# The first block of an eight-core transformer kernel: a first task's indices spread within SBUF, and another order of its transfers

### Which function is being tuned?

```python
def _ghost_linear(x, idx, lut):
    w = lut[idx]                      # idx: 688 x 256 (gate, up), 256 x 688 (down), values 0..15
    return jnp.einsum('bsh,oh->bso', x, w)
gate = _ghost_linear(x, gate_idx, lut)
up = _ghost_linear(x, up_idx, lut)
h = silu(gate) * up
return _ghost_linear(h, down_idx, lut)
...
x = x + attention(layernorm(x), wq, wk, wv, wo)   # its first norm and q, k, v projection: first block
x = x + experts(layernorm(x), ...)
x = x + delta_attention(layernorm(x), ...)
x = x + lut_ffn(layernorm(x), lut, gate_idx, up_idx, down_idx)
```

### What does the change do?

Task 0 has no scratch store: once VectorE has rounded its indices, sixteen transfers from SBUF to SBUF spread them, eight issued by SyncE and eight by ScalarE. The loads of the projection's weights are issued before anything that waits. VectorE, not ScalarE, rounds task 1. SyncE issues the index loads of tasks 1, then 2 and 3, and so on, ahead of the copies. The causal table is no longer among the loads that the projection waits for: it is loaded on its own and cast behind task 3. ScalarE rounds one task further ahead, and splits keys in another place in its order.

```diff
+        def spread_first(queue, quads):
+            queue.wait_ge(raw_ready, 1)
+            a, b = tasks[0]["raw"]
+            n = b - a
+            for q in quads:
+                for g in range(QUADS):
+                    queue.dma_start(index_bf[ROWS * q:ROWS * (q + 1), 0, g * n:(g + 1) * n],
+                                    raw_bf[ROWS * g:ROWS * (g + 1), a:b]).then_inc(index_copied[0], 16)
...
             def _(act):
                 act.dma_start(x[:, :, :], x_in).then_inc(x_loaded, 16)
                 act.dma_start(C["ident"], C["ident_in"]).then_inc(ident_loaded, 16)
+                for dst, src in qkv_loads:
+                    act.dma_start(dst, src).then_inc(qkv_loaded, 16)
...
-                store_index(0)
-                for dst, src in qkv_loads:
-                    act.dma_start(dst, src).then_inc(qkv_loaded, 16)
-                round_index(1)
+                spread_first(act, range(2, QUADS))
                 store_index(1)
+                act.dma_start(C["causal"], C["causal_in"]).then_inc(causal_loaded, 16)
                 norm_copy(act, w, banks[0], xnT_psum, xnT_ready)
                 for c in range(2, 4):
                     round_index(c)
                     store_index(c)
+                split.keys(act, 0)
                 for c in range(n_tasks):
-                    if c and c + 3 < n_tasks:
-                        round_index(c + 3)
-                        store_index(c + 3)
-                    if c < 3:
-                        split.keys(act, c)
+                    if c + 4 < n_tasks:
+                        round_index(c + 4)
+                        store_index(c + 4)
                     store_weights(c)
+                    if c < 2:
+                        split.keys(act, c + 1)
...
             def _(sp):
                 load_index(0)
+                load_index(1)
...
                 sp.dma_start(values[:, :], C["lut_values_in"]).then_inc(values_loaded, 16)
-                load_index(1)
-                for c in range(n_tasks):
+                spread_first(sp, range(2))
+                load_index(2)
+                load_index(3)
+                copy_index(1)
+                load_index(4)
+                copy_index(2)
+                load_index(5)
+                load_index(6)
+                for c in range(3, n_tasks):
                     copy_index(c)
-                    if c + 2 < n_tasks:
-                        load_index(c + 2)
...
             def _(dve):
                 norm_apply(dve, x, w, rstd_ready, xn_ready)
+                dve.wait_ge(index_loaded[1], 16 * len(tasks[1]["loads"]))
+                second = slice(*tasks[1]["raw"])
+                dve.tensor_copy(raw_bf[:, second], index[:, second]).then_inc(raw_ready, 1)
...
                 dve.wait_ge(qkv_loaded, 16 * len(qkv_loads))
-                dve.wait_ge(ident_loaded, 16)
-                dve.tensor_copy(C["ident_bf"], C["ident"])
-                dve.tensor_copy(C["causal_bf"], C["causal"])
...
+                    if c == 3:
+                        dve.wait_ge(ident_loaded, 16)
+                        dve.tensor_copy(C["ident_bf"], C["ident"])
+                        dve.wait_ge(causal_loaded, 16)
+                        dve.tensor_copy(C["causal_bf"], C["causal"])
...
-        weight("qkv", "causal", [P], io["causal"])
+        C["causal"], C["causal_in"] = sb("causal", [P, P])[:, :], io["causal"]
```

More of the change, by code:

```diff
@@ L148, in start @@
         raw_ready, lut_mm, weights_ready = sem("raw_ready"), sem("lut_mm"), sem("lut_weights_ready")
-        index_stored = [sem(f"index_stored_{c}") for c in range(n_tasks)]
+        index_stored = [None] + [sem(f"index_stored_{c}") for c in range(1, n_tasks)]
+        causal_loaded = sem("causal_loaded")
         index_copied = [sem(f"index_copied_{c}") for c in range(n_tasks)]
         split = Split(ar, sem)
+        def spread_first(queue, quads):
[6 more added lines that the diff above has]
+                                    raw_bf[ROWS * g:ROWS * (g + 1), a:b]).then_inc(index_copied[0], 16)
         with nc.Block() as block:
@@ L266, in one_hots @@
                     width = tasks[c]["width"]
-                    dve.wait_ge(index_copied[c], 16 * QUADS)
+                    dve.wait_ge(index_copied[c], 16 * QUADS * (1 if c else QUADS))
                     for v in range(PASSES):
```

### Where does the old version spend its time?

How to read it: one execution, slowest core, us unless ns; L and a number is a source line. 1 busy time by engine, 2 the same in 40 slices (tenths; PEclk the granted TensorE clock), 3 DMA queues, 4 the chain that set the end, 5 groups by cost and what they waited for, 6 DMA issues and landing times. The chain is left out here.

```text
span 574.4 us, 10855 instructions; the slowest of 8 cores (568.3 to 574.4 us)
## 1 busy us (share of the span) xinstructions
PE 462.5 (81%) x3696; PEld 350.2 (61%) x3696; DVE 416.3 (72%) x1197; ACT 320.4 (56%) x954; POOL 116.6 (20%) x127
## 2 busy tenths in 40 slices
PE   2575897796877789998887976958699899999777
PEld 1354675695562367686665755956585577767555
DVE  2775795684689868888776966857799678887421
ACT  1232893483862548776556943628732668775411
POOL 3000200670210012432400005812100122242100
PEclk9999899696987969999987996979989899999979
DMA  7783788000010300000000000000200200000000
GB/s 172 173 187 85 229 246 281 26 1 1 5 48 0 74 1 1 2 19 2 2 0 1 2 2 1 0 2 4 47 0 38 55 2 1 2 2 2 1 0 18
DMA packets 29846, 24.92 MB, mean 43 GB/s; under 512 B 17440, under 2 KB 28000, under 8 KB 29024
## 3 DMA queue, kind: packets, MB, share of 16 engines
q1 hardware_dynamic: 27408, 22.33, 15.1%
q10 hardware_dynamic: 2384, 1.90, 1.1%
HBM read 21.23 MB, written 3.00 MB: 42 GB/s over the span
## 5 line engine op out<-in xcount | busy, mean ns | idle before, releaser
L1249 POOL TENSOR_TENSOR work<-work,neg_half 128x4 f32<-128x4 f32 x16 | 16.5, 1031 | 112.2 <-DVE work L1994 112.2
L1354 PE MATMUL bank<-g_w,work 128*128 128x512 f32 x56 | 30.9, 692 | 10.1 <-DVE work L1904 4.6
L1904 DVE TENSOR_TENSOR work<-work 128x110 f32<-128x110 f32 (+20 forms) x236 | 38.5, 241 | 0.1
L250 PE MATMUL bank<-lut_one_hot,lut_diag 128*32 128x344 bf16 (+1 forms) x648 | 25.0, 308 | 14.2 <-DVE lut_one_hot L273 14.2
L1471 PE MATMUL bank<-o_w,work 128*128 128x256 f32 x128 | 32.2, 397 | 2.3 <-ACT work L1692 2.3
L1752 DVE SCALAR_TENSOR_TENSOR work<-bank,conv_w,work 128x253 f32<-128x253 f32 (+2 forms) x72 | 29.3, 474 | 6.1 <-ACT work L1569 6.0
L273 DVE TENSOR_SCALAR lut_one_hot<-lut_index_bf,lut_values 128x2752 bf16<-128x2752 bf16 (+1 forms) x28 | 22.1, 853 | 15.4 <-DMA lut_index_bf<-scratch_index 15.4
L250 PEld LDWEIGHTS bank<-lut_one_hot,lut_diag 128*32 128x32 bf16 x648 | 18.8, 100 | 21.2 <-issue 16.0
L1752 DVE SCALAR_TENSOR_TENSOR work<-psum_scores,conv_w,work 128x253 f32<-128x253 f32 (+2 forms) x72 | 29.1, 474 | 3.3 <-ACT work L1569 3.3
L349 PE MATMUL psum_scores<-ident,work 128*128 128x128 f32 x28 | 7.7, 411 | 27.9 <-DVE work L340 27.9
L1218 POOL TENSOR_TENSOR work<-work 128x512 f32<-128x512 f32 x16 | 21.5, 1341 | 41.8 <-ACT work L1612 41.8
(11 more groups left out here) (278 smaller groups left out, 1299.6 us busy)
## 6 DMA issues: line engine op xcount, KB each, us to landing
qkv_w<-in_qkv_wT SPq DMA_DIRECT2D x1, 3072.0 KB, 23.9
lut_index_bf<-scratch_index SPq DMA_DIRECT2D x16, 172.0 KB, 4.6
gate_up<-in_gate_up SPq DMA_DIRECT2D x1, 2304.0 KB, 12.5
g_w<-in_g_wT SPq DMA_DIRECT2D x1, 2048.0 KB, 26.1
o_w<-in_o_wT SPq DMA_DIRECT2D x1, 2048.0 KB, 15.6
lut_index_bf<-scratch_index SPq DMA_DIRECT2D x12, 128.0 KB, 3.8
down<-in_down SPq DMA_DIRECT2D x1, 1152.0 KB, 18.6
work<-scratch_kk SPq DMA_DIRECT2D x8, 128.0 KB, 2.6
```

The source lines that it names most:

```text
L250: mm = pe.matmul(out, diag[:, v, part, :], hot[:, (PASSES * c + v) % HOTS, a:b], start=(v == 0 and part == 0), stop=(v == PASSES - 1 and p ...
L1249: pool.tensor_tensor(rms, rms_b, C["neg_half"][:, 0:DREP], ALU.pow).then_inc(rms_ready, 1)
L1354: mm = pe.matmul(gate_bank[n], w["xnT"][:, k, chunk(c)], C["g_w"][:, k, g * 512:(g + 1) * 512], start=(k == 0), stop=(k == KD - 1))
L1904: dve.tensor_tensor(out, a, b, op).then_inc(inv_part[part], 1)
```

### What were the times without the change?

| What | Value |
|---|---|
| Median of three runs | 577.95 us |
| The profiled execution's own time | 576.09 us |
| Its span, slowest core (core 2) | 574.4 us (cores: 568.3 to 574.4) |
| Busy, whole span | PE 81%, DVE 72%, ACT 56%, POOL 20% |
| First instruction of attention (POOL memset, SP weight loads) | 57.62 us |
| `one_hots` comparisons on DVE, all seven tasks | 22.1 us busy, 15.4 us idle ahead of them |
| `expand` matmuls on PE, all seven tasks | 25.0 us busy, 14.2 us idle ahead of them |

### What did the forecast say?

The prediction took VectorE, idling only for index copies, to pace the first block. Its terms, 5.2 - 1 - 1 + 6.5 - 0.5 = 9.2 us saved, gave 568.5 us, range 564.5 to 573.

### Faster or slower?

The kernel now needs 1.0% less time.

The changed kernel took 572.08 us (median of six runs, 570.82 to 574.76) against 578.91 us for the kernel before (six runs); the ratio is 0.9898, 95% interval 0.9873 to 0.9924, so about 5.9 us of 578.9 were saved. Measured again on another occasion, with the kernel before at 580.14 us, the same kernel gave 0.9928 (0.9900 to 0.9957), 4.2 us. Times are medians over all runs, while ratios, and the savings worked out from them, leave out runs that a slower state of the chip disturbed. The time lies within 2% of before, as held likeliest, and inside the range, but near its upper end: the sum had come to 9.2 us. The second ratio, applied to the 577.95 us of before, gives 573.8 us, just above the range.

A forecast was written before the change was run, and what follows sets the result against it.

The forecast's parts named there:

- as held likeliest: Whole kernel: time within 2% of before, given a chance of 0.73.
- What bounds the block: First block: VectorE sets the pace, idling only for index copies, 15.4 us in all, 8.0 of it ahead of task 0.
- Task 0 starts 5.2 us sooner, at 12.5 us: Task 0's sixteen pieces: issued until 9 us at about 0.45 us each, last landing at 12.5 us instead of 17.7.
- The rotation waits 1 us for the projection: Rotation of the second tile: projection at 12 to 17.5 us, behind ScalarE's ten transfers, costs about 1 us.
- The copy of task 1 costs 1 us of waiting: Ahead of task 1: its copy competes with index loads, roughly 4.1 MB ending near 21 us, another 1 us of waiting.
- The extra cast for task 1 costs 0.5 us: First block: the extra cast for task 1 costs 0.5 us.
- The 7.4 us of waits between tasks nearly vanish, 6.5 us kept: Between tasks: later loads no longer stand behind copies, so the 7.4 us nearly vanish; 6.5 us counted as gain.
- some 218 GB/s is the DMA engines' full rate: DMA engines in the first block: busy share 0.81 at 177 GB/s, so some 218 GB/s is full.
- The end of the block follows VectorE at the same distance: End of the first block, behind VectorE's last one-hot: the prediction's sum had no term for this distance.
- The later stages keep what the first block gains: Stages behind the first block: they start sooner with their own loads and should keep the 9.2 us.
- The rival: Task 0's pieces land after 20 us, old waits stay, about 580 us; no own chance, slower by over 2% 0.02.

### Why was the prediction wrong in size?

The main cause of the outcome is this. The change saves time in two ways that overlap: task 0 starts sooner without its store and copy through HBM, and the index loads of later tasks are issued before SyncE stands waiting for stores (the load of task 4 at 16.5 us instead of 24.4; SyncE's waits for stores 11.0 us instead of 24.7; medians of eight cores). It saved 5.9 us in a first measurement and 4.2 us in a second, not the 9.2 forecast, because the DMA engines were already busy 0.78 to 0.85 of the time up to 40 us, and the copies of tasks 2, 3 and 5 still came too late. Task 2 shows it best: its load stands behind the pieces of task 0 (issued at 11.2 us, before at 10.9), its store then needs 6 us, in the traffic of the transfers that now run beside it, until the copy can follow, and so the copy is issued at 22.9 us, before at 22.3. With everything of the change kept and half of each copy left out, the copy of task 2 followed its store after 3.3 us, at 19.9 us, VectorE no longer idled for a copy on any core, attention began at 48.9 us where the full kernel on the same chip began it at 54.0 us, and the ratio was 0.9834 against 0.9928. Fixed delays in that chain, with the order of issue unchanged, would have kept the waits.

- **What bounds the block: right.** VectorE's idling for index transfers was named as the thing to shorten. It fell from 14.2 us (6.8 ahead of task 0 and 7.4 ahead of the others, medians of eight cores) to 4.1 us, 6.6 us in the second measurement, and attention began 5.4 or 3.4 us earlier. (Attention's first transfer at 57.62 us was taken as the time when the last results leave ScalarE; that was 56.77 us, and the barrier lies between.)
- **Task 0 starts 5.2 us sooner, at 12.5 us: this size was wrong.** On the slowest core of each trace it did (17.71 to 12.75 us), but those are different cores, so the match is luck; by medians it was 16.9 to 14.2, 2.7 us, and 3.4 us in the second measurement. SyncE took 5.4 us to issue its eight pieces and ScalarE 5.1 us, not 3.6: one took 0.61 us, while 0.45 us is about what a copy from HBM takes to issue (0.43 us before, median).
- **The rotation waits 1 us for the projection: right in size.** The median over the cores was 1.2 us, and 0.9 us in the second measurement; on the slowest core it was 2.3 us. There ScalarE ends its issues at 12.06 us and then loads its function table (1.28 us) before the copy that feeds the projection, which so starts at 14.13 us. With VectorE making that copy the projection started about 1 us earlier (median) and the kernel's ratio was 0.9889, no different from the changed kernel's. VectorE then waited 2.7 us for the copy of task 2, so the projection did not set the end.
- **The copy of task 1 costs 1 us of waiting: too much.** The median wait was zero, since the rotation ended later than that copy.
- **The extra cast for task 1 costs 0.5 us: not seen.** It took 0.51 us on VectorE at 8.40 us, ahead of a point at which VectorE waited 1.7 us for task 0's pieces in any case.
- **The 7.4 us of waits between tasks nearly vanish, 6.5 us kept: this step failed.** 2.4 us stayed in the first measurement and 5.1 us in the second, so 5.0 and 2.3 us were gained. The reason given, that the later loads no longer stand behind copies, holds in part for tasks 3 to 6, whose loads each have one or two copies fewer ahead of them, and not for task 2, whose load moved from behind a copy to behind eight pieces. The forecast had also estimated that some 218 GB/s is the DMA engines' full rate for this traffic, but used it for task 1 alone; for tasks 2 to 6 it reasoned only from the order of issue. A task of 688 columns passes the engines three times, with 344 KB (load), 172 KB (store) and 688 KB (copies), and these passages lengthen when others run beside them: from the issue of task 2's store to that of its copy it took 3.9 us before and with the spread alone, 6.0 and 6.1 us with the whole change, 3.3 us with half of each copy left out (differences of medians over the cores). A copy's landing rose from 4.2 us to 4.5 and 5.3, and fell to 3.1 with half the bytes.
- **The end of the block follows VectorE at the same distance: a term that was missing.** From the last one-hot to the start of attention it took 2.8 us before and 3.9 us after (medians; 3.6 in the second measurement). TensorE's last expansion ended 1.3 us behind VectorE before and 2.4 us after: where VectorE hardly pauses ahead of the last tasks, TensorE has no time to catch up.
- **The later stages keep what the first block gains: right.** 5.4 us at the start of attention and 5.9 us in the time; 3.4 and 4.2 us in the second measurement.
- **The rival, pieces that land after 20 us so that the old waits stay and the time is 580 us: not seen.** The pieces landed 2.3 us after their issue (median, slowest core). What was right in it is that loaded DMA engines can eat a gain, but it was a later store and copy that they held up.

Put together by medians, the first measurement is 2.7 for task 0, less 1.2 for the rotation, plus 5.0 for the waits, less 1.1 at the end: 5.4 us, which is what attention gained. The second is 3.4 - 0.9 + 2.3 - 0.8 = 4.0 us where attention gained 3.4; medians need not add up exactly.

How much is due to which part: with task 0 sent through HBM as before and all else changed, the kernel saved 4.0 us (0.9931); with the spread alone and the old order of loads it saved 3.0 us (0.9948). The changed kernel saved 5.9 and 4.2 us, so the parts seem to overlap. With the index loads of tasks 2 and 3 moved ahead of SyncE's pieces, and the same bytes, the ratio was 0.9857: task 0 starts 2.3 us later, but task 1 only 1.5 us later, and the load of task 2 is issued at 5.1 us and its copy at 19.7, no longer late (median wait zero). So the missing gain is a matter of which bytes go first as well as of how many there are. What stays open is how much of the 0.9898 against 0.9928 is chance, and thus the share of the spread: 0.2 to 1.9 us by the ratios, but their intervals overlap, so neither nothing nor some 4 us is excluded.

The Trainium skill, "DMA: Bandwidth & Descriptors", section "Issuing engines are not separate DMA queues", says that transfers begun by different engines run on the same 16 DMA engines and interleave, and that several issuing engines save sequencer time only. The traces agree: with 688 KB of loads ahead of SyncE's pieces, ScalarE's eight pieces, on another queue, landed in 5.1 us (median) instead of 2.3.

### What carries over to other kernels?

When transfers are moved earlier, add up the bytes due by each deadline and hold them against the rate at which the DMA engines are already busy, for every deadline and not only the first: an order of issue adds no rate, it only chooses whose bytes go first. Then follow each transfer's place in its queue before and after, as a reordering that helps most of them can leave one where it was, and that one may set the pace. Early bytes spent on a first task with slack behind it, as task 0 here, may be worth more to a later one. And read before and after on the same cores or as medians over all cores, as the slowest core changes between executions and its timeline can show twice the gain (here 5.0 us where the median was 2.7).

### What did the runs show of the hardware that was not expected?

Here a transfer of 43 KB from SBUF to SBUF took longer to issue than a copy of 172 KB from HBM to SBUF, 0.61 us against 0.43 (medians). The transfers of the changed kernel's slowest core, with duration of the issue in ns (min/median/max):

```profile
L222 SPq DMA_DIRECT2D lut_index_bf<-scratch_index x24: 303/432/1177, 14.6 to 41.8; - x24
L161 SPq DMA_DIRECT2D lut_index_bf<-bd x8: 591/614/829, 5.8 to 10.6; - x8
L161 ACTq DMA_DIRECT2D lut_index_bf<-bd x8: 587/614/615, 5.9 to 10.3; - x8
```

The sixteen pieces hold both queues for over 5 us. Load on the DMA engines is not what makes their issue long: with the index loads of tasks 2 and 3 ahead of the pieces, they landed in 5.2 and 5.1 us instead of 2.3, and yet were issued in 585 and 600 ns (medians of the two queues). The runs do not show what does.

Single issues can take far longer than the median. The longest copy took 1177 ns to issue, against 492 ns before, and 1672 ns in the kernel with the loads ahead of the pieces. It is open why: with half of each copy left out one still took 1019 ns.
